# Slot products of half the rows for each pair of heads, and a new order of a batch's products on TensorE

## The edit

The four slots of a row now lie on four neighbouring partitions, so that heads 0 and 1 of a group are in partitions 0 to 63 and heads 2 and 3 in 64 to 127. `kbd` has two head columns in place of four, and a slot product takes 64 rows at array position 0 or 64. The keys for the maxima come from a tile of their own, `kb`, four more DMAs in all. One call of `scores` now makes the products of two groups: four slot products, then four maxima products, into both banks, which it waits for together. In a step of TensorE the numerator and `project_q` stand ahead of the four maxima's scores, and the second call of `scores` behind them. ScalarE normalises a batch one step earlier, behind its second exponential.

```diff
-                return slice(0, R) if s == 0 else slice(R + s - 1, P, G - 1)
+                return slice(s, P, G)
...
+            def key_bounds(n):
+
+                sp.wait_ge(k_hi, min(n, 2) + 1)
+                if n >= 2:
+                    sp.wait_ge(km_done, 4 * (n - 1))
+                sp.dma_start(kb[n % 2][:, :, :].bitcast(F32), khl[:, 0, 256 * n:256 * n + 256].bitcast(F32))\
+                  .then_inc(kb_loaded[n], 16)
...
-                    ks[0:R, :, ds(M * b, M)].bitcast(F32).unsqueeze(2).to_broadcast([R, G, HG, M]),
+                    kb[b // 4 % 2][:, :, M * (b % 4):M * (b % 4) + M].bitcast(F32).unsqueeze(2).to_broadcast([R, G, HG, M]),
...
-                    ks[:, :, ds(M * b, M)].bitcast(F32).unsqueeze(2).to_broadcast([P, G, HG, M]),
-                    hsel[:, :].unsqueeze(1).unsqueeze(3).to_broadcast([P, G, HG, M]), ALU.mult)\
+                    ks[:, :, ds(M * b, M)].bitcast(F32).unsqueeze(2).to_broadcast([P, G, 2, M]),
+                    esel[:, :].unsqueeze(1).unsqueeze(3).to_broadcast([P, G, 2, M]), ALU.mult)\
...
-                nc.scalar.activation(pt[par][:, 2 * k:2 * k + 2, :],
+                first = 4 * (k // 2) + k % 2
+                nc.scalar.activation(pt[par][:, first:first + 3:2, :],
...
-                if has(i + 3):
-                    if i in (1, 5, 9):
-                        act.wait_ge(scales_ready, 2 + i // 4)
-                    normalise(i + 3, 1 - par)
+                if i == 1:
+                    act.wait_ge(scales_ready, 2)
+                    normalise(4, 0)
...
+                    if k == 1 and has(i + 4):
+                        if i in (4, 8):
+                            act.wait_ge(scales_ready, 2 + i // 4)
+                        normalise(i + 4, par)
...
-                wait(pe, exp_done, 4 * b + k - 1)
+                wait(pe, exp_done, 4 * b + k)
+                for e in range(2):
+                    for a in range(2):
+                        rows = slice(M * a, M * a + M)
+                        mm(t_bank[a][:, N * e:N * e + N], kbd[par][rows, k + e, :, :], qs[turn][rows, k + e, :],
+                           e == 0, False, tile_position=(M * a, 0))
                 for a in range(2):
-                    o = t_bank[k % 2][:, N * a:N * a + N]
-                    mm(o, kbd[par][:, k, 2 * a:2 * a + 2, :], qs[turn][:, k, :], True, False)
-                    last = mm(o, rsel[:, 2 * k + a, :], qm[turn][:, 0, :], False, True)
-                last.then_inc(t_mm, 1)
+                    for e in range(2):
+                        last = mm(t_bank[a][:, N * e:N * e + N], rsel[:, 2 * (k + e) + a, :], qm[turn][:, 0, :],
+                                  False, e == 1)
+                    last.then_inc(t_mm, 1)
...
-                for k in range(2):
-                    if has(i):
-                        scores(i, k, turn)
+                if has(i):
+                    scores(i, 0, turn)
...
                 if has(i + 1):
                     max_transposed(i + 1, 1 - par)
-                for k in range(2):
+                if isinstance(i, int) and i == 1:
+                    values(3)
+                if has(i - 1):
+                    numerator(i - 1, 1 - par)
+                if has(i + 3):
+
+                    pe.wait_ge(mct_done, i + 2)
+                    project_q(i + 3)
+                for k in range(4):
                     if has(i + 2):
                         scores_for_max(i + 2, k, ahead)
                 if has(i):
                     scores(i, 2, turn)
-                if has(i + 2):
-                    scores_for_max(i + 2, 2, ahead)
-                if has(i + 3):
-
-                    pe.wait_ge(mct_done, i + 2)
-                    project_q(i + 3)
-                if isinstance(i, int) and i == 1:
-                    values(3)
-                if has(i):
-                    scores(i, 3, turn)
-                if has(i + 2):
-                    scores_for_max(i + 2, 3, ahead)
                 if has(i - 1):
-                    numerator(i - 1, 1 - par)
                     denominator(i - 1, 1 - par, 0)
                     denominator(i - 1, 1 - par, 1)
```

More of the change, by code:

```diff
@@ L58 @@
 NVEC = 6 + KH
-NCONST = P + NVEC + HG + 2 * R
+NCONST = P + NVEC + HG + 2 + 2 * R
 WQ, WK, WV, WP, W1, W2 = 0, C, 2 * C, 3 * C, 4 * C, 4 * C + HID
@@ L84, in xattn_block @@
         hsel = consts[:, P + NVEC:P + NVEC + HG]
-        vsel = consts[:, P + NVEC + HG:NCONST].rearrange("p (a r) -> p a r", a=2)
+        esel = consts[:, P + NVEC + HG:P + NVEC + HG + 2]
+        vsel = consts[:, P + NVEC + HG + 2:NCONST].rearrange("p (a r) -> p a r", a=2)
         row = sb("row", [P, 2, C], F32)
@@ L130, in xattn_block @@
         qs = [sb(f"qs{p}", [P, G, N], F32R) for p in range(4)]
-        kbd = [sb(f"kbd{p}", [P, G, HG, M], F32R) for p in range(2)]
+        kbd = [sb(f"kbd{p}", [P, G, 2, M], F32R) for p in range(2)]
+        kb = [sb(f"kb{p}", [R, G, 4 * M], F32R) for p in range(2)]
         vbd = [sb(f"vbd{p}", [P, G, 2, R], F32) for p in range(2)]
@@ L183, in xattn_block @@
             sem("cn_ready"), sem("ct_tr"), sem("ct_ready"), sem("ct_twice"), sem("k_mm"), sem("k_hi"), sem("k_split"))
-        ks_loaded, ks_first = [sem(f"ks_loaded{n}") for n in range(4)], sem("ks_first")
+        ks_loaded, kb_loaded = ([sem(f"ks_loaded{n}") for n in range(4)], [sem(f"kb_loaded{n}") for n in range(4)])
         wk_ready, wv_ready, cshift_ready, cn1_ready = sem("wk_ready"), sem("wv_ready"), sem("cshift_ready"), sem("cn1_ready")
@@ L297, in key_slot @@
                 sp.dma_start(ks[slot_rows(s), :, cols].bitcast(F32), khl[:, part, cols].bitcast(F32))\
-                  .then_inc(ks_first if n == 0 and s == 0 else ks_loaded[n], 16)
+                  .then_inc(ks_loaded[n], 16)
+            def key_bounds(n):
[4 more added lines that the diff above has]
+                  .then_inc(kb_loaded[n], 16)
             def key_slots(n, parts=(0, 1)):
@@ L322, in _ @@
                 copy_mask(sp, b, b)
+            key_bounds(0)
             key_slots(0)
@@ L329, in _ @@
             copy_mask(sp, 3, 3)
+            key_bounds(1)
             key_slots(1, (0,))
@@ L344, in _ @@
                     key_slot(n, part, s)
+                if b in (6, 10):
+                    key_bounds(2 + b // 10)
                 if b in (5, 6, 7):
@@ L422, in _ @@
             pool.wait_ge(ld_v, 16)
-            pool.wait_ge(ks_first, 16)
+            pool.wait_ge(kb_loaded[0], 16)
             k_for_max(0, 0)
             k_for_max(1, 1)
-            pool.wait_ge(ks_loaded[0], 48)
+            pool.wait_ge(ks_loaded[0], 64)
             k_slots(0, 0)
@@ L454, in two @@
                 project_bias(first + 1)
+            pool.wait_ge(kb_loaded[1], 16)
             pool.wait_ge(ks_loaded[1], 64)
@@ L459, in _ @@
             two(4)
+            pool.wait_ge(kb_loaded[2], 16)
             pool.wait_ge(ks_loaded[2], 64)
@@ L465, in _ @@
             two(8)
+            pool.wait_ge(kb_loaded[3], 16)
             pool.wait_ge(ks_loaded[3], 64)
@@ L665, in step @@
                         x_copied(i + 3)
+                    if k == 0 and i == 1:
+                        v_copied(3)
                     if k == 1 and has(i + 3):
                         q_high(i + 3, (turn + 3) % 4)
-                    if k == 2 and i == 1:
-                        v_copied(3)
+                    if k == 1 and has(i + 4):
+                        if i in (4, 8):
+                            act.wait_ge(scales_ready, 2 + i // 4)
+                        normalise(i + 4, par)
                     if k == 3 and i in (3, 7):
@@ L690, in _ @@
             exps(B - 1, 2, 1)
+            exps(B - 1, 3, 1)
             h_high(0, 0)
-            exps(B - 1, 3, 1)
             inverse(B - 2, s_bank[3])
@@ L1088, in scores @@
                     pe.wait_ge(mct_done, b + 1)
-                if isinstance(b, int) and b == 0 and k < 2:
-                    pe.wait_ge(v_ready, 1 + k)
-                wait(pe, exp_done, 4 * b + k - 1)
+                if isinstance(b, int) and b == 0 and k == 0:
+                    pe.wait_ge(v_ready, 2)
+                wait(pe, exp_done, 4 * b + k)
[4 more added lines that the diff above has]
+                           e == 0, False, tile_position=(M * a, 0))
                 for a in range(2):
-                    o = t_bank[k % 2][:, N * a:N * a + N]
-                    mm(o, kbd[par][:, k, 2 * a:2 * a + 2, :], qs[turn][:, k, :], True, False)
-                    last = mm(o, rsel[:, 2 * k + a, :], qm[turn][:, 0, :], False, True)
-                last.then_inc(t_mm, 1)
+                    for e in range(2):
+                        last = mm(t_bank[a][:, N * e:N * e + N], rsel[:, 2 * (k + e) + a, :], qm[turn][:, 0, :],
+                                  False, e == 1)
+                    last.then_inc(t_mm, 1)
             def weighted(nd, par, lhs, off, a):
@@ L1175, in first_step @@
                 scores(0, 0, 0)
-                scores(0, 1, 0)
```

(16 more changed lines are left out.)

## The program it belongs to

```python
xq = layer_norm(x, qn_w, qn_b)
ctx = layer_norm(context, cn_w, cn_b)
q = (xq @ q_w).reshape(B, N, H, D)
kv = (ctx @ kv_w).reshape(B, M, 2, H, D)
k, v = (kv[:, :, 0], kv[:, :, 1])
attn = jnp.einsum('bnhd,bmhd->bhnm', q, k) * scale
attn = jnp.where(xa_mask[:, None, :, :], neg, attn)
attn = jax.nn.softmax(attn, axis=-1)
out = jnp.einsum('bhnm,bmhd->bnhd', attn, v).reshape(B, N, C)
x = x + out @ proj_w + proj_b
h = layer_norm(x, n2_w, n2_b)
h = gelu(h @ fc1_w + fc1_b) @ fc2_w + fc2_b
return x + h
```

## Where the time went without the edit

| | |
|---|---|
| median of 3 runs | 189.85 us (188.59 to 190.0) |
| the profiled execution, its time | 189.31 us |
| the profiled execution, its span | 187.5 us |
| TensorE busy | 171.0 us (91%), 1502 matmuls |
| VectorE busy | 126.5 us (67%) |
| ScalarE busy | 124.1 us (66%) |
| GpSimd busy | 99.7 us (53%) |
| TensorE on the chain that ended last | 81% |
| exponentials of the attention | start from 26.9 to 126.3 us |

### Its profile

The page is one execution under the profiler, slowest core; times in us unless marked ns, Lnnn a source line. Parts: engine busy times, 40 slices in busy tenths (PEclk is TensorE's granted clock), DMA queues, the critical chain, the costliest instruction groups (busy, mean ns, idle before and its releaser), DMA issues.

```text
span 187.5 us, 4360 instructions
## 1 busy us (share of the span) xinstructions
PE 171.0 (91%) x1502; PEld 142.2 (76%) x1502; DVE 126.5 (67%) x380; ACT 124.1 (66%) x258; POOL 99.7 (53%) x83
## 2 busy tenths in 40 slices
PE   0388878899999999999999999999899999999994
PEld 0366667877887698779877877666798998899893
DVE  7996598567998677997789888378888134141111
ACT  4878958678777777887778766746897336426500
POOL 8305799399888679787977767300132202202200
PEclk9999999999999999999999999999999999999999
DMA  4966999897688677668774650000002101102103
GB/s 170 347 177 206 200 196 201 227 220 185 215 205 174 171 191 171 151 159 168 155 206 123 167 144 3 0 3 0 0 0 59 31 25 58 56 0 59 56 0 112
DMA packets 24497, 23.40 MB, mean 125 GB/s; under 512 B 2176, under 2 KB 22912, under 8 KB 24480
## 3 DMA queue, kind: packets, MB, share of 16 engines
q1 hardware_dynamic: 24432, 23.05, 48.8%
q0 software_dynamic: 48, 0.13, 0.3%
HBM read 4.30 MB, written 2.10 MB: 34 GB/s over the span
## 4 chain that ended last, share of the span: by engine, by line
PE 81%; ACT 6%; DVE 6%; DMA 4%; issue 2%; DVEq 0%; SPq 0%; ACTq 0%
PE bank L1016 75%; DMA qm<-qhl 2%; DMA cs<-in_ctx 2%; PE bank L1053 2%; PE bank L1079 2%; PE bank L1242 2%; DVE mc L850 1%; PE bank L1029 1%; ACT pt L632 1%; DVE stats L803 1%; ACT L695 1%; ACT pt L704 1%; DVE qhl L842 1%; ACT qhl L554 1%; DVE cn L814 1%
## 5 line engine op out<-in xcount | busy, mean ns | idle before, releaser
L850 DVE TENSOR_REDUCE mc<-bank 128x8 f32<-128x512 f32 x64 | 40.8, 682 | 2.8 <-PE bank L1016 2.7
L632 ACT ACTIVATE pt<-bank 128x512 f32<-128x512 f32 x64 | 36.6, 596 | 6.4 <-PE bank L1016 6.2
L399 POOL TENSOR_TENSOR kbd<-ks,consts 128x1024 fp32r<-128x1024 f32 x16 | 30.6, 1913 | 12.2 <-PE bank L1016 12.1
L391 POOL TENSOR_TENSOR km<-ks,consts 32x1024 fp32r<-32x1024 f32 x16 | 30.5, 1906 | 11.6 <-DMA ks<-khl 10.4
L1016 PE MATMUL bank<-qs,kbd 128*128 128x256 f32 x128 | 35.7, 307 | 0.6 <-ACT pt L632 0.3
L704 ACT ACTIVATE pt<-bank,b 128x512 f32<-128x512 f32 x32 | 21.7, 690 | 19.3 <-PE bank L1016 19.2
L486 POOL TENSOR_TENSOR cs<-x,row 128x512 f32<-128x512 f32 x8 | 10.3, 1290 | 44.6 <-DVE cn L965 31.7
L1016 PE MATMUL bank<-qm,rsel 128*128 128x256 f32 x128 | 32.2, 280 | 0.0
L1016 PEld LDWEIGHTS bank<-w,pt 128*128 128x128 f32 x256 | 29.7, 192 | 0.6
L1016 PE MATMUL bank<-w,pt 128*128 128x128 f32 x256 | 29.7, 275 | 0.0
L1016 PEld LDWEIGHTS bank<-qs,kbd 128*128 128x128 f32 x128 | 24.1, 188 | 3.8 <-issue 1.7
(11 more groups left out here) (108 smaller groups left out, 268.7 us busy)
## 6 DMA issues: line engine op xcount, KB each, us to landing
qs<-qhl SPq DMA_DIRECT2D x64, 128.0 KB, 3.2
qm<-maskt SPq DMA_DIRECT2D x16, 256.0 KB, 3.7
ks<-khl SPq DMA_DIRECT2D x16, 128.0 KB, 2.7
qm<-qhl SPq DMA_DIRECT2D x16, 128.0 KB, 3.3
out<-cn SPq DMA_DIRECT2D x7, 256.0 KB, 2.2
xs<-in_x SPq DMA_DIRECT2D x2, 512.0 KB, 6.5
xs<-in_x SPq DMA_DIRECT2D x4, 256.0 KB, 3.6
w<-in_weights SPq DMA_DIRECT2D x3, 256.0 KB, 3.7
```

The costliest lines, as they stand in the source:

```text
L391: nc.gpsimd.tensor_tensor(km[par][0:R, :, :, :], ks[0:R, :, ds(M * b, M)].bitcast(F32).unsqueeze(2).to_broadcast([R, G, HG, M]), hsel[0:R, ...
L399: nc.gpsimd.tensor_tensor(kbd[par][:, :, :, :], ks[:, :, ds(M * b, M)].bitcast(F32).unsqueeze(2).to_broadcast([P, G, HG, M]), hsel[:, :].u ...
L632: nc.scalar.activation(pt[par][:, 2 * k:2 * k + 2, :], t_bank[k % 2][:, :].rearrange("p (j n) -> p j n", j=2), ACT.Exp, scale=SCALE).then_ ...
L850: nc.vector.tensor_reduce(mc[par][:, t, RX + 8 * half:RX + 8 * half + 8], s_bank[k][:, :].rearrange("p (h m) -> p h m", m=M), AX.X, ALU.ma ...
```

## On the chip

Slower: a run takes 15.7% more time than it did.

The changed kernel takes 219.59 us (median of 4 runs, 217.94 to 221.21) against 189.93 us before: 1.157 times as long, with a 95% interval of 1.147 to 1.168. The forecast was 196.5 us, with a range of 188.5 to 203.5 us.

The account below looks back on a forecast made before the run. TensorE was taken as the bound, 6.23 us a batch. With 0.6 us saved and waits added, five plain batches at +0.2 and eight at up to +1.5 us gave at most +13 us; about half, +6.5, made 196.5 us (188.5 to 203.5).

Parts of the forecast that it names:

- The direction: Whole kernel: slower by over 1%, chance 0.73, with 196.5 us predicted.
- the main cause: TensorE at the numerator: moved early, it overwrites the bank the previous batch's quotient still reads, so TensorE waits for VectorE.
- The size of the single wait: TensorE at the early numerator: about 0.75 us in a plain batch, about 2.1 us where row statistics precede the quotient.
- 0.75 us in a plain step: TensorE would reach the numerator about 0.75 us before the quotient ends, making a plain batch 6.4 us.
- 2.1 us in eight steps: Eight batches with row statistics ahead of VectorE's quotient: a stall of about 2.1 us, a batch of 7.7 us.
- One reading: VectorE's quotient ending at 82.03, read as behind row statistics, 1.9 us after the numerator's new place at 80.14.
- the credit of 0.6 us a batch: TensorE's slot products: at most 0.5 us from halving eight products' price, perhaps 0.1 us from one round fewer.
- one round fewer between product types: TensorE: one round fewer between fp32 and fp32r products may save another 0.1 us a batch.
- The halving of the sum: Total of the batches: about half of the at most +13 us was taken, +6.5 us.
- up to +13 us: Whole kernel: five plain batches at +0.2 us and eight at up to +1.5 us give +13 us at most.
- overlap with other waits: Early batches: their added time was expected to coincide with other waits, the reason for taking about half.
- the expansion of the keys on GpSimd: GpSimd: its smaller expansions were said to be off the path; no size of effect was given.

## Afterwards

### Why the prediction was wrong

**The direction and the main cause were right: the numerator was moved ahead of the quotient that has to clear its bank.** The forecast said that TensorE would wait for VectorE's quotient at the numerator. With the numerator and the query projection put back, and nothing else, the changed kernel fell from 219.59 to 196.44 us; with the numerator alone moved early in the kernel before, that rose from about 190 to 217.48 us. The bank holds numerator and denominator. Once the numerator stands early in a step, denominators, inverse, quotient and next numerator form a ring with most of TensorE's step inside. At full clock a step then takes 7.2 us instead of 6.25 us, 8.5 us where the row statistics of the residual precede the quotient, and up to 9.1 us where VectorE has work of the layer norm of x there.

**The size of the single wait was nearly right, in sum somewhat too large.** Forecast were 0.75 us in a plain step and 2.1 us in eight steps where VectorE has statistics first; the changed kernel shows 0.25 to 0.98 us in four steps and 1.16 to 2.17 us in eight, 15.7 us in 12 waits. The idle times shown leave out 0.14 us each: a plain step takes 7.19 us with a wait of 0.26 us, against 6.79 us with the numerator put back and no wait. That makes 17.4 us, where the forecast's own numbers make 5 x 0.75 + 8 x 2.1 = 20.6 us. That work ahead of the quotient lengthens the ring was tested: with the row statistics behind the quotient, the altered steps fell from 8.47 to 7.18 us and the time by 5.7 us.

One reading was lucky. The quotient that ends at 82.03 us in the kernel before, from which the 2.1 us were worked out, has no row statistics ahead of it. The scales of the layer norm of x stand between its operations:

```profile
79.72 0.41 DVE L866 TENSOR_TENSOR dr<-bank,rden 128x256 f32<-128x256 f32 x1
80.22 0.17 DVE L782 TENSOR_SCALAR bank<-var 128x8 f32<-128x8 f32 x1
...
81.62 0.41 DVE L870 SCALAR_TENSOR_TENSOR on<-dr,bank 128x256 f32<-128x256 f32 x1
```

Row statistics gave waits of 1.54 us in the changed kernel, the scales 1.63 us.

**The step that failed was the credit of 0.6 us a batch.** The forecast halved the price of eight slot products, because two of them sit in different halves of the array, and added 0.1 us for one round fewer between product types. There was no such gain. Without any waiting, a step of TensorE came to 6.79 us with half rows and the new grouping, and to 6.47 us with whole rows and the new grouping, against 6.25 us before: the half rows cost 0.32 us and the grouping 0.22 us. Instead of -0.6 us the term is +0.54 us in a steady step. From the first to the sixteenth numerator, the kernel with the numerator put back takes 94.2 us against 88.4 us before, 5.8 us more, where 13 credits would have made it 7.8 us less: 13.6 us in all. The products do start in pairs, as two narrow windows of TensorE's timeline in the changed kernel show:

```profile
112.71 0.38 PE L1037 MATMUL bank<-qs,kbd 64*128 64x256 f32 x2
...
112.93 0.28 PE L1037 MATMUL bank<-qs,kbd 64*128 64x256 f32 x2
```

But a pair follows a pair after 0.22 us, where whole products follow each other after 0.12 us: two halves at once took about as long as two wholes in turn. The changes between 64 and 128 rows cost another 0.28 us around each group of four (projection ahead +0.17, maxima products behind +0.11). The Trainium skill, "TensorEngine Tiling (Array Packing)", section "Key Properties", says that changing the tiling mode, not just the tile, drains TensorE. The lost 0.28 us at the two changes agree with it, though no run separates a drain from other causes, and the 0.22 us between the pairs lies inside one mode.

**The halving of the sum was the second fault.** The forecast added up to +13 us and then took half, since early batches would "overlap with other waits". Nothing of that kind happened. The quotient is waited for at the second numerator already (0.87 us) and at each one up to the twelfth, and before, TensorE had in these steps only one wait of 0.50 us for a transfer that could have been overlapped.

**A term was left out: the clock.** The mean granted clock of the profiled run is 0.969, so (1 - 0.969) x 219.4 = 6.8 us of full-speed time was withheld. Timeline of TensorE in the changed kernel, then its windows (length, busy time with count, granted clock, DMA):

```profile
88.44 1.93 PE L1037 MATMUL bank<-pt,vbd 128*32 128x256 f32 x16 [2.17 <-DVE on L891]
98.60 1.88 PE L1037 MATMUL bank<-pt,vbd 128*32 128x256 f32 x16 [1.63 <-DVE on L891]
```

```profile
98.50:99.00 0.50, 0.40 (x8) 0.72 0.00 0
99.00:99.50 0.50, 0.50 (x12) 0.50 0.00 0
...
102.50:103.00 0.50, 0.50 (x6) 1.00 0.00 0
```

The numerator that takes 1.07 us at full clock takes 1.9 us here: TensorE had waited 1.63 us and was then granted 0.50, the 1.2 GHz level, from about 98.8 to 102.1. The step from this numerator to the next (98.60 to 107.39) takes 8.79 us, and one with the same wait at its end and the full clock 7.19 us (64.06 to 71.25): such a stretch costs 1.6 us, and four of them an estimated 6.4 us. It isn't each wait that does it: behind the 1.54 us at 115.86 the clock stayed at its full level. With the numerator put back, no wait for the quotient is left, and in the profiled run the clock stays at 1.0.

**The terms close.** From the first to the twelfth numerator the changed kernel takes 95.1 us (37.66 to 132.79) and the one with the numerator put back 74.0 us (39.41 to 113.42). The difference of 21.1 us is 14.8 us of waits, 11 times 0.14 us beside them and three stretches of low clock at 1.6 us. For the whole kernel, the forecast's 13 us before halving, less 3.2 us for smaller waits, plus 13.6 us for the credit and 6.4 us for the clock, make 29.8 us; measured were 29.7 us. The split behind the twelfth numerator, where the pipeline runs empty, was not worked out step by step, so the close agreement of this last sum is in part luck.

**What made almost no difference** was the expansion of the keys on GpSimd, 30.6 us down to 16.6 us, as forecast. With whole rows in the new order TensorE waited for it once, 0.7 us.

### What to carry to other kernels

When a consumer is moved forward in a software pipeline, add up the ring through the buffer that it overwrites: its producer, every engine that must read the old content, what stands ahead of that read on those engines, and back. If the sum exceeds the step, expect the pipeline to take the ring's time, however idle the other engines are: here VectorE was busy for 58% of the span and set the pace. And cost a cheaper form of an instruction by the distance of starts from the group ahead to the group behind, not by its rows or its busy time: here half the rows cost 0.32 us a step more.

### What the runs showed of the hardware that was not expected

- Half-row products in the two halves of the array start together, but pairs are 0.22 us apart for 256 columns of fp32r data, against 0.12 us between whole products. Four of them took 0.43 to 0.44 us, four whole ones behind the fp32 projection 0.56 us.
- The first maxima product behind the half-row products holds TensorE for 0.11 us longer than behind whole ones (a group of four 0.57 against 0.46 us), and the projection ahead 0.17 us longer.
- The granted clock can fall to 0.50 behind waits of 1.5 to 2.2 us in an engine that is else busy: it did so behind four of the twelve waits of the changed kernel's profiled run, behind the longest (2.17 us, twice) and behind one of 1.63 and one of 1.54 us, but not behind others of the same length. One such stretch, about 3.3 us long, made a step 1.6 us longer.
